# QKV stage without GpSimd arithmetic, v rows stored from ScalarE's queue, one store for both parts of q and k, third attention bias loaded sooner, FFN base add behind z

## What was changed

In the QKV stage bv is added by TensorE: two more products for each 128 tokens, of a matrix with ones in its first row and zeros elsewhere with the high and the low part of bv. ScalarE rounds v straight from the two banks, VectorE takes the low part from the banks (two instructions of 128x512), and the tile v is gone. VectorE, not ScalarE, takes x out of the banks and adds bo in the same instruction, between the two low parts of q. GpSimd keeps rstd and the gathers. The store of v moves from SyncE's queue to ScalarE's, issued behind the q and k work of the next batch (for the last batch, at once). The high and low part of q or k lie side by side in SBUF and in the scratch, so that one store of 4 KB runs takes the place of two of 2 KB runs. In the attention stage the biases of the third and fourth head are issued two heads sooner. In the FFN stage GpSimd waits for z before it adds b2 to x4 (base). The core of the diff:

```diff
@@ -1337,8 +1338,15 @@
             by_token = lambda ap: ap.rearrange("p h t d -> p t h d")
-            return (by_token(v_parts[h][:, :, :, 0:HD]), by_token(v_parts[h][:, :, :, HD + 1:VW]),
-                    v[:].rearrange("p t (h d) -> p t h d", d=HD))
+            return by_token(v_parts[h][:, :, :, 0:HD]), by_token(v_parts[h][:, :, :, HD + 1:VW])
+
+        def piece(h, n, part):
+
+            which = "qk"[n // DC]
+            return qk_parts[h][:, n, QK_PIECES.index((which, part)) % 2]
+
+        def in_bank(j):
+            return row_bank[j][:].rearrange("p (t h d) -> p t h d", h=H, d=HD)
 
@@ -1352,18 +1360,11 @@
                         eng.wait_ge(qk_split, 4 * (b + 1) + n + 1)
-                        for part, src in (("hi", qk_hi), ("lo", qk_lo)):
-                            piece = QK_PIECES.index(("qk"[which], part))
-                            eng.dma_start(k["qk_rows"][first:first + H // DC, piece:piece + 1].rearrange("h o d s -> h (o d) s"),
-                                          src[b % 2][:, n, :].bitcast(F32)).then_inc(qk_stored[b % 2], 16)
-
-                def store_v(b):
-                    eng.wait_ge(v_split, b + 1)
-                    eng.dma_start(k["v_rows"][b * H:(b + 1) * H].rearrange("h p n -> p h n"),
-                                  v_parts[b % 2][:].bitcast(F32).rearrange("p h t n -> p h (t n)")).then_inc(v_stored[b % 2], 16)
+                        eng.dma_start(k["qk_rows"][first:first + H // DC, :, 2 * which:2 * which + 2].rearrange("h d o s -> (h d) (o s)"),
+                                      qk_parts[b % 2][:, n].bitcast(F32).rearrange("p o s -> p (o s)")).then_inc(qk_stored[b % 2], 16)
 
                 def store_x3(b):
-                    eng.wait_ge(x3_ready, b + 1)
+                    eng.wait_ge(x3_sb, b + 2)
                     eng.dma_start(tokens(k["x3"][b]), x3[b % 2][:]).then_inc(x3_stored[b % 2], 16)
@@ -1381,10 +1382,9 @@
                         load(b + 3)
-                    store_v(b)
                 store_x3(B - 1)
                 for h in two:
-                    eng.wait_ge(qk_stored[h], 16 * 8 * (PAIRS + 1))
+                    eng.wait_ge(qk_stored[h], 16 * 4 * (PAIRS + 1))
                     eng.wait_ge(v_stored[h], 16 * (PAIRS + 1))
@@ -1405,17 +1405,6 @@
 
-                def v_low(b):
-                    eng.wait_ge(v_high, b + 1)
-                    hi, lo, whole = v_views(b % 2)
-                    eng.tensor_tensor(lo, whole, hi.bitcast(F32), ALU.subtract).then_inc(v_split, 1)
-
-                def add_bo(b):
-                    eng.wait_ge(x3_sb, b + 2)
-                    eng.tensor_tensor(x3[b % 2][:], x3[b % 2][:], k["bo"][:].unsqueeze(1).to_broadcast([P, TT, D]), ALU.add
-                                      ).then_inc(x3_ready, 1)
-
-                half = TT // 2
                 gather(0, range(TT))
@@ -1425,13 +1414,7 @@
                     if b + 3 < B:
-                        gather(b + 3, range(half))
-                    if b > 0:
-                        add_bo(b - 1)
-                    if b + 3 < B:
-                        gather(b + 3, range(half, TT))
-                    v_low(b)
-                add_bo(B - 1)
+                        gather(b + 3, range(TT))
 
@@ -1454,6 +1437,13 @@
 
+                def add_bv(t):
+
+                    for n, part in enumerate(bv_parts):
+                        last = eng.matmul(row_bank[t // 2][:, t % 2 * D:(t % 2 + 1) * D], first_row[:], part[:], start=False,
+                                          stop=(n == 1))
+                    return last
+
                 def values(b):
@@ -1461,11 +1451,12 @@
                                 last = eng.matmul(row_bank[t // 2][:, t % 2 * D:(t % 2 + 1) * D], xt[b % 2][:, c, rows],
-                                                  wt[2][:, c, :], start=(c == 0 and q == 0), stop=(c == DC - 1 and q == 2))
+                                                  wt[2][:, c, :], start=(c == 0 and q == 0), stop=False)
+                        last = add_bv(t)
                     last.then_inc(v_ps, 1)
...
                 def x_back(b):
-                    eng.wait_ge(v_added, b + 1)
+                    eng.wait_ge(v_split, b + 1)
                     for t in range(TT):
@@ -1498,54 +1490,53 @@
                 def queries_keys(b):
-                    eng.wait_ge(qk_stored[b % 2], 16 * 8 * (b // 2 + 1))
+                    eng.wait_ge(qk_stored[b % 2], 16 * 4 * (b // 2 + 1))
                     for n in range(4):
...
                         eng.wait_ge(qk_ps, 4 * b + n + 1)
-                        for dst in (qk, qk_hi[b % 2]):
+                        for dst in (qk[:, n, :], piece(b % 2, n, "hi")):
                             if n < DC:
-                                last = eng.activation(dst[:, n, :].rearrange("c (t p) -> c p t", p=P),
+                                last = eng.activation(dst.rearrange("c (t p) -> c p t", p=P),
                                                       qk_bank[n][:].rearrange("c (p t) -> c p t", p=P),
...
                             else:
-                                last = eng.activation(dst[:, n, :], qk_bank[n][:], ACT.Identity, bias=bias[:, n:n + 1],
+                                last = eng.activation(dst, qk_bank[n][:], ACT.Identity, bias=bias[:, n:n + 1],
                                                       scale=1.0)
...
 
-                def x3_out(b):
-                    eng.wait_ge(x3_stored[b % 2], 16 * (b // 2 + 1))
-                    eng.wait_ge(x3_ps, b + 1)
-                    for j in two:
-                        last = eng.copy(x3[b % 2][:, j * TT // 2:(j + 1) * TT // 2, :].rearrange("p t d -> p (t d)"), row_bank[j][:])
-                    last.then_inc(x3_sb, 1)
+                def store_v(b):
+                    eng.wait_ge(v_split, b + 1)
+                    eng.dma_start(k["v_rows"][b * H:(b + 1) * H].rearrange("h p n -> p h n"),
+                                  v_parts[b % 2][:].bitcast(F32).rearrange("p h t n -> p h (t n)")).then_inc(v_stored[b % 2], 16)
 
...
                     eng.wait_ge(v_stored[b % 2], 16 * (b // 2 + 1))
-                    eng.wait_ge(v_added, b + 1)
-                    hi, _, whole = v_views(b % 2)
-                    eng.copy(hi, whole).then_inc(v_high, 1)
+                    eng.wait_ge(v_ps, b + 1)
+                    hi, _ = v_views(b % 2)
+                    for j in two:
+                        eng.copy(hi[:, j * TT // 2:(j + 1) * TT // 2], in_bank(j)).then_inc(v_high, 1)
 
...
                 for h in two:
-                    eng.sem_inc(qk_stored[h], 16 * 8)
+                    eng.sem_inc(qk_stored[h], 16 * 4)
                     eng.sem_inc(v_stored[h], 16)
-                    eng.sem_inc(x3_stored[h], 16)
                 eng.wait_ge(set_once, 1)
...
                     if b > 0:
-                        x3_out(b - 1)
+                        store_v(b - 1)
                     if b + 1 < B:
...
                     v_out(b)
-                x3_out(B - 1)
+                    if b == B - 1:
+                        store_v(b)
 
...
                 def mix(b):
-                    step = Chain(eng, dve, 5 if b == 0 else 8 + 2 * TT + 3 * (b - 1) - 2)
+                    step = Chain(eng, dve, 8 if b == 0 else 11 + 2 * TT + 3 * (b - 1) - 2)
                     h = b % 2
@@ -1591,26 +1582,41 @@
                     eng.wait_ge(qk_sb, 4 * b + n + 5)
-                    eng.tensor_tensor(qk_lo[b % 2][:, n, :], qk[:, n, :], qk_hi[b % 2][:, n, :].bitcast(F32), ALU.subtract
+                    eng.tensor_tensor(piece(b % 2, n, "lo"), qk[:, n, :], piece(b % 2, n, "hi").bitcast(F32), ALU.subtract
                                       ).then_inc(qk_split, 1)
 
-                def add_bv(b):
-                    if b > 0:
-                        eng.wait_ge(v_split, b)
-                    eng.wait_ge(v_ps, b + 1)
+                def x3_out(b):
+                    eng.wait_ge(x3_stored[b % 2], 16 * (b // 2 + 1))
+                    eng.wait_ge(x3_ps, b + 1)
+                    for j in two:
+                        last = eng.tensor_tensor(x3[b % 2][:, j * TT // 2:(j + 1) * TT // 2, :],
+                                                 row_bank[j][:].rearrange("p (t d) -> p t d", d=D),
+                                                 k["bo"][:].unsqueeze(1).to_broadcast([P, TT // 2, D]), ALU.add)
+                    last.then_inc(x3_sb, 1)
+
+                def split_v(b):
+                    hi, lo = v_views(b % 2)
                     for j in two:
                         rows = slice(j * TT // 2, (j + 1) * TT // 2)
-                        last = eng.tensor_tensor(v[:, rows, :], row_bank[j][:].rearrange("p (t d) -> p t d", d=D),
-                                                 k["bv"][:].unsqueeze(1).to_broadcast([P, TT // 2, D]), ALU.add)
-                    last.then_inc(v_added, 1)
-
+                        eng.wait_ge(v_high, 2 * b + j + 1)
```

(47 more changed lines are left out.)

## The program it belongs to

```python
x = _ln(src) * (1.0 + scale) + shift
q = (x @ Wq + bq).reshape(B, S, N_HEAD, HEAD_DIM).transpose(0, 2, 1, 3)
k = (x @ Wk + bk).reshape(B, S, N_HEAD, HEAD_DIM).transpose(0, 2, 1, 3)
v = (x @ Wv + bv).reshape(B, S, N_HEAD, HEAD_DIM).transpose(0, 2, 1, 3)
scores = jnp.einsum('bhqd,bhkd->bhqk', q / math.sqrt(HEAD_DIM), k)
scores = scores + attention_bias
scores = jnp.where(src_mask, -jnp.inf, scores.astype(jnp.float32))
probs = jax.nn.softmax(scores, axis=-1).astype(v.dtype)
ctx = jnp.einsum('bhqk,bhkd->bhqd', probs, v)
ctx = ctx.transpose(0, 2, 1, 3).reshape(B, S, D)
x = x + (ctx @ Wo + bo)
h = _ln(x) * g2 + beta2
ff = _gelu2(h @ W1 + b1) @ W2 + b2
return x + ff
```

## Baseline

| what | before |
| --- | --- |
| time, median of three | 1813.19 us |
| profiled execution, its own time | 1812.52 us |
| its span | 1810.8 us |
| TensorE busy | 1583.0 us, 87% |
| VectorE busy | 1463.3 us, 81% |
| ScalarE busy | 1283.2 us, 71% |
| GpSimd busy | 898.5 us, 50% |
| QKV stage, 720 to 838 us: VectorE busy in each 19 to 20 us | 15.5 to 17.2 us |
| QKV stage, 720 to 838 us: granted clock of TensorE | 0.76 to 0.89 |
| QKV stage, 720 to 838 us: mean busy share of the DMA engines | 0.68 to 0.87 |
| 862 to 885 us (end of QKV, start of attention): TensorE, VectorE busy | 1.70 and 4.93 us of 23 |
| attention: wait of TensorE for its first q and k | 19.8 us, once |
| attention: wait of GpSimd for the third head's bias | 2.2 us, once |
| FFN: wait of TensorE for the first z | 8.2 us, once |
| FFN: later waits of TensorE's weight loads for z | 1.7 us in 7 |

### Its profile

One profiled execution on the slowest core, in us unless ns is written; L12 is line 12 of the kernel. 1 busy time (PEld: TensorE's weight loads), 2 busy tenths in 40 slices (PEclk: granted clock), 3 DMA queues, 4 the chain that ended last, 5 costly groups with the idle time before them and its releaser, 6 DMA issues. The chain is left out here.

```text
span 1810.8 us, 38056 instructions
## 1 busy us (share of the span) xinstructions
PE 1583.0 (87%) x10427; PEld 1293.1 (71%) x10427; DVE 1463.3 (81%) x3314; ACT 1283.2 (71%) x2419; POOL 898.5 (50%) x652
## 2 busy tenths in 40 slices
PE   5674299999999993676499999999999999599998
PEld 3342299999999992665377777777777777488887
DVE  3776588888888884886499999999999999456765
ACT  2586366666667662565499999999999999454553
POOL 2267400000000005773599988989989999123443
PEclk9786599999999996887799999999999999799999
DMA  2635667677776654787798888888888888111210
GB/s 64 215 134 181 243 226 240 228 226 227 235 235 227 222 178 170 242 260 234 238 280 264 260 275 254 270 266 269 264 261 275 259 257 259 54 30 41 70 39 32
DMA packets 216499, 371.30 MB, mean 205 GB/s; under 512 B 46981, under 2 KB 148294, under 8 KB 199558
## 3 DMA queue, kind: packets, MB, share of 16 engines
q1 hardware_dynamic: 210054, 353.85, 61.8%
q0 software_dynamic: 6400, 16.92, 2.7%
HBM read 301.71 MB, written 68.98 MB: 205 GB/s over the span
## 5 line engine op out<-in xcount | busy, mean ns | idle before, releaser
L1894 ACT ACTIVATE att_probs<-att_negated,att_neg_max 128x512 f32<-128x512 f32 x512 | 373.0, 729 | 21.7 <-DVE att_neg_max L1941 21.7
L1950 DVE TENSOR_TENSOR att_pT_lo<-att_pT_bank,att_pT_hi 128x512 fp32r<-128x512 f32 x512 | 351.2, 686 | 0.4 <-ACT att_pT_hi L1902 0.3
L1401 POOL DMA_INDIRECT qkv_e_row<-scratch_e_rows,kept_row_i x64 | 65.4, 1022 | 502.6 <-POOLq L1108 484.6
L1848 PE MATMUL att_pT_bank<-kept_ident,att_probs 128*128 128x128 f32 x2048 | 307.4, 273 | 0.0
L1902 ACT CAST att_pT_hi<-att_pT_bank 128x512 fp32r<-128x512 f32 x512 | 296.0, 578 | 5.5 <-PE att_pT_bank L1848 0.2
L1848 PEld LDWEIGHTS att_pT_bank<-kept_ident,att_probs 128*128 128x128 f32 x2048 | 255.3, 140 | 43.9 <-issue 0.7
L1839 PE MATMUL att_score_bank<-att_qk 128*128 128x512 f32 x512 | 241.4, 472 | 21.9 <-DMA att_qk<-scratch_qk_rows 19.8
L1860 PE MATMUL att_mix_bank<-att_pT_hi,att_v 128*33 128x512 f32 x512 | 222.1, 434 | 1.1 <-ACT att_mixed L1908 1.1
L1860 PE MATMUL att_mix_bank<-att_pT_lo,att_v 128*33 128x512 f32 x512 | 201.6, 394 | 0.0
L1202 PE MATMUL moe_down_bank<-moe_w_hi,moe_hid_hi 128*128 128x256 f32 x624 | 179.9, 288 | 0.9 <-DVE moe_hid_lo L1267 0.7
L1941 DVE CUSTOM_DVE_ANT_0 att_negated<-att_score_bank,attention_ahead_bias 128x512 f32<-128x512 f32 x256 | 175.3, 685 | 6.3 <-PE att_score_bank L1839 1.9
(11 more groups left out here) (356 smaller groups left out, 4164.5 us busy)
## 6 DMA issues: line engine op xcount, KB each, us to landing
attention_ahead_bias<-in_fside_Bx16xSxS_dram SPq DMA_DIRECT2D x64, 1024.0 KB, 5.5
att_bias<-in_fside_Bx16xSxS_dram SPq DMA_DIRECT2D x64, 1024.0 KB, 5.5
moe_w<-in_L_cond_exp_w_dram SPq DMA_DIRECT2D x58, 1024.0 KB, 7.1
att_qk<-scratch_qk_rows SPq DMA_DIRECT2D x384, 64.0 KB, 5.0
moe_ahead_w<-in_L_cond_exp_w_dram SPq DMA_DIRECT2D x20, 1024.0 KB, 5.8
scratch_e_rows<-moe_out SPq DMA_DIRECT2D x39, 256.0 KB, 2.1
scratch_v_rows<-qkv_v_parts SPq DMA_DIRECT2D x8, 1056.0 KB, 11.0
att_v<-scratch_v_rows SPq DMA_DIRECT2D x128, 66.0 KB, 4.4
```

What stands on the lines that cost most here:

```text
L1401: eng.indirect_dma_start(e_row[b % 2][j][:, t, :], None, k["e_rows"], bass.IndirectOffsetOnAxis(k["row_i"][:, at:at + 1], 0)).then_inc(don ...
L1848: last = eng.transpose(pT_bank[s % 4][:, c * P:(c + 1) * P], probs[s % 4][:, c * P:(c + 1) * P], k["ident"][:])
L1894: eng.activation(probs[s % 4][:], negated[s % 4][:], ACT.Exp, bias=neg_max[s % 4][:], scale=-1.0).then_inc(probs_ready, 1)
L1950: eng.tensor_tensor(pT_lo[j % 2][:, :, cols], pT_bank[s % 4][:].rearrange("p (c q) -> p c q", q=P), pT_hi[j][:, :, cols].bitcast(F32), ALU ...
```

## Timing with the edit

The kernel now needs 1.2% less time.

| what | before | after |
| --- | --- | --- |
| time, median | 1813.52 us (1808.64 to 1814.11) | 1792.32 us (1789.55 to 1793.66) |
| ratio, 95% interval | | 0.9882, 0.9867 to 0.9898 |
| profiled execution, its own time and span | 1812.52, 1810.8 us | 1789.55, 1787.8 us |
| VectorE, GpSimd busy | 1463.3, 898.5 us | 1428.6, 861.1 us |
| first z of QKV to first z of the last batch (seven batches) | 130.7 us | 121.8 us |

The profiled executions differ by 23.0 us, the medians by 21.2. The two QKV rows hold 20.3 of the 23.0, FFN 2.5, and attention has lost 0.6; 0.8 lie ahead of the first z.

The account below looks back on a forecast made before the run. The prediction took VectorE's chain, standing during GpSimd's adds, to bound the QKV batch, with no engine full. Terms 10 + 5.5 + 1 + 4, about 20 us, gave 1792 us, between 1784 and 1803.

Parts of the forecast that it names:

- no limit stood beside VectorE's chain: QKV stage: no engine is full, a batch lasts about 19.6 us, and VectorE carries most of its chain.
- rival on ScalarE's queue: QKV: stores meet DMA rings 68 to 87% busy, ScalarE stands 2 to 3 us a batch; 1820 us; slower: chance 0.03.
- Both GpSimd adds hold VectorE up, by 2.3 and 2.0 us a batch: QKV: VectorE stands during GpSimd's 128x1024 adds; removing them gives back about 2.3 us (mixing) and 2.0 (xT's low parts).
- About 1.8 us of it lost to v coming later, 1.0 us to taking out x: QKV batch: later v leaves about 0.2 of the second add's 2.0 us; VectorE taking x with bo costs 1.0 us.
- 1.4 to 1.5 us shorter a batch, 10 us over seven: QKV batches: net of both adds removed and work moved, each 1.4 to 1.5 us shorter, 10 us over seven.
- The end of the stage 5.5 us shorter: QKV's end: last values not behind ScalarE's q and k work (1.5 us), last v store some 4 us sooner; 5.5 together.
- The third bias sooner, 1 us: Attention: the third bias, for which GpSimd waited 2.2 us, comes sooner, worth 1 us.
- FFN, 2 us for the first z and 2 us after it: FFN: z no longer slowed beside the base add; 2 us on the first batch, 2 more after, nearly hidden behind TensorE.

## Looking back

### Why the prediction came close, and where it missed

The main cause: the QKV stage had two limits of the same length, and the change took both away. One was VectorE's chain with GpSimd's adds of 128x1024 in it. The other was the stores of q and k, whose destination in the scratch had 8 heads as its slowest dimension: while SyncE issued only such stores the DMA engines were busy a half (0.50, 158 GB/s), and 1.08 with 314 GB/s where the same stores had the new order. Medians of the kernels that separate them:

| arithmetic of the stage | adds on GpSimd, old order | adds, new order | no adds, old order | no adds, new order |
| --- | --- | --- | --- | --- |
| as before | 1812.3 to 1813.5 us | 1808.6 us | 1810.3 us | 1773.9 us |
| as in the change | not run | 1812.7 us | 1811.0 us | 1792.3 us |

(As before, "no adds" leaves out the add of bo and the low part of v; as in the change, "adds" are extra ones on a spare tile, and "old order" has the old stores too.) Either limit alone holds the stage near its old length. From the first z of QKV to the start of attention it took 173.1 us before, 173.1 without the adds, 167.4 with the new order alone and 134.4 with both; in the changed kernel 152.8, with two unneeded adds 175.0, with the old order and stores 172.2. Removing the adds from the kernel before brought 2 us, the new order alone 4; both together 38.7.

A third candidate is TensorE's granted clock, which rose from 0.78 to 0.85 in this stretch. It did not set the kernel before: its batches took 19.6 us whether TensorE was busy 12.07 or 13.28 us of them. Between the changed kernel and those with the adds or the old order back, TensorE's busy time in the stretch differs by 3.8 and 1.9 us, where the stretches differ by 22.2 and 19.4.

- The forecast was 1792 us, and 1792.32 was measured. Its account was half of the cause, so that so near a hit is luck: it gave the new order of the scratch no term at all. With the old order and stores the changed kernel takes 1811.0 us, outside the range of 1784 to 1803. The step that failed is that no limit stood beside VectorE's chain. The busy share of the DMA engines (0.68 to 0.87) entered only a rival on ScalarE's queue; while SyncE issued only q and k stores a share of 0.50 was all they reached, which fits half of the engines full (no run shows them one by one). The 23.0 us between the profiled executions are 8.9 in the batches, 11.4 at the end of the stage, 2.5 in FFN, 0.8 ahead of the stage and -0.6 in attention; the forecast had 10, 5.5, 4, nothing and 1.
- "Both GpSimd adds hold VectorE up, by 2.3 and 2.0 us a batch": right, once the stores no longer hold the stage. With the new order and no adds a steady batch (the mean of the five from the third z to the last) fell from 19.6 to 14.8 us, 4.8 us. With two unneeded adds in the changed kernel it rose from 17.8 to 21.1.
- "About 1.8 us of it lost to v coming later, 1.0 us to taking out x": the sum is right in size, its two parts were not measured apart. A steady batch took 17.8 us in the change and 14.8 with the adds left out and nothing put in their place, 3.0 us, of which 1.7 is TensorE's busy time (13.1 against 11.4 us a batch). What was moved is not free: 1773.9 against 1796.1 us for the change without its two edits behind the QKV stage.
- "1.4 to 1.5 us shorter a batch, 10 us over seven": steady batches went from 19.6 to 17.8 us, and all seven took 130.7 us and take 121.8, 8.9 us.
- "The end of the stage 5.5 us shorter": mis-sized. From the last z to the start of attention it went from 42.4 to 31.0 us, 11.4 us. The forecast put 4 us of it on the v store going out sooner. It went out 9.5 us sooner after the last z (21.65 against 31.14 us), but ScalarE's queue is not why: with that store back on SyncE's queue the kernel still took 1792.2 us, and with two stores for each of q and k as well 1791.6. In the kernel before the new order alone took 5.6 us off this stretch (36.8 us), and the adds gone as well another 6.5 (30.3 us). With the old order it stayed long whatever the arithmetic, 48.7 us without the adds and 45.2 in the changed kernel.
- "The third bias sooner, 1 us": not borne out. GpSimd's wait for that bias went from 2.2 to 0.4 us, but its wait for the fifth head's from 1.2 to 4.5, and attention went from 695.4 to 696.0 us in the change. With the two late edits undone it took 698.0, but the kernel before with the new order, which has the bias late too, took 696.6 us and without the adds 696.4, no more than the four kernels with the new order and the bias sooner (696.0 to 697.0). The new order itself, which the forecast left out here too, makes attention about 1 us longer: the three kernels with the old one took 695.0 to 695.7.
- "FFN, 2 us for the first z and 2 us after it": right in size, though this pair of traces shows only 2.5 us in all (234.6 to 232.1 us). In five kernels in which the base add waits for z the time from the first z to the end was 230.0 to 232.1 us, in the five others 234.5 to 235.5, 3.7 us between the means. The first z fell from 3.40 to 1.38 us. A later batch, of which TensorE is busy nearly all, took 28.1 us and now takes 27.8, in the profiled execution of the change only the last three.
- The rival, that stores from ScalarE's queue run into full DMA rings (1820 us), did not come about: the store took ScalarE's queue 0.38 us, once 1.06. Transfers did set a limit, but in the kernel before. With all stores on SyncE the changed kernel took 14.3 us to issue the eight q and k stores of the last batch in the old order and 7.2 in the new one.

Why attention is about 1 us longer with the new order was not tried; with the new order alone its first three loads of q and k took 1.73 us to issue against 1.29.

### What to carry to other kernels

Before pricing a shorter chain, look for a second limit of the same length: find a stretch where only one kind of transfer is under way and read its share and rate there, since a mean share of 0.77 over the stage hid stores that ran at 0.50. When two limits have the same length, removing one can bring next to nothing (2 and 4 us here) while both together bring 39 us. Arithmetic on GpSimd next to VectorE instructions with two SBUF inputs costs VectorE about the length of the GpSimd instruction (2.6 to 2.9 us for an add of 2.3 to 2.4), also when nobody waits for its result. A small term is better read from all traces that share an edit than from one pair: one pair showed 2.5 us where ten traces show 3.7, and another 2.0 where the others show none.

### What was not expected of the hardware

- Stores of 256 KB with 2 KB runs went at 158 GB/s with 8 x 16 rows as destination, and at 314 GB/s in the kernel before with only the order new, which makes it 128 evenly spaced rows. In the changed kernel with its other store edits undone this order alone is between 1810.95 and 1791.61 us.
- Slow stores hold up others: a v store took 11.0 us to land in the kernel before, 6.2 with the new order alone, though nothing about it was changed.
- A share of 0.99 is not the end of the DMA engines. The changed kernel reached it over 18 us (739 to 757) at 312 GB/s, but the kernel with the new order and no adds ran whole batches of 15.2 and 14.2 us at 1.08 and up to 358 GB/s:

```profile
749.15:764.33 15.18, 11.92 (x64) 10.56 (x64) 11.66 (x29) 10.93 (x16) 9.89 (x9) 0.89 1.08 358
734.99:749.15 14.16, 10.63 (x64) 8.92 (x64) 11.57 (x29) 10.93 (x16) 10.12 (x9) 1.00 1.08 344
```

- The changed kernel's steady batches follow TensorE instead: each is 4.6 to 4.7 us longer than TensorE's busy time in it (the number behind the length). That busy time goes with the granted clock, the third number from the end (0.90, then 0.79 of 2.4 GHz):

```profile
757.15:774.47 17.32, 12.61 (x72) 11.25 (x72) 12.83 (x33) 10.16 (x14) 10.27 (x10) 0.90 0.96 307
774.47:793.20 18.73, 14.02 (x72) 12.66 (x72) 12.83 (x33) 10.12 (x14) 10.26 (x10) 0.79 0.90 282
```

  In the kernel before two batches of the same length had TensorE busy for different times:

```profile
740.38:759.96 19.58, 12.07 (x64) 10.55 (x64) 16.76 (x30) 10.97 (x15) 14.52 (x11) 0.85 0.81 256
799.18:818.75 19.57, 13.28 (x64) 11.74 (x64) 16.76 (x29) 10.97 (x15) 14.57 (x12) 0.77 0.80 255
```
